# First attention: the turned keys of each head in a tile of 128 rows of its own, zeros in the other rows

### What does this kernel compute?

```python
b, n, _ = x.shape                       # 2, 512
qk = (x @ Wqk_w.T + Wqk_b).reshape(b, n, H, E, 2)      # H = 8, E = 8
q = jnp.transpose(qk[..., 0], (0, 2, 1, 3))
k = jnp.transpose(qk[..., 1], (0, 2, 1, 3))
v = jnp.transpose((x @ Wv_w.T + Wv_b).reshape(b, n, H, E), (0, 2, 1, 3))
scores = jnp.einsum('bhqd,bhkd->bhqk', q, k)
attn = jax.nn.softmax(scores, axis=-1) / HEAD_DIM ** 0.5
out = jnp.einsum('bhsl,bhlv->bhsv', attn, v)
...
x = _layernorm(x + out @ Wo_w.T + Wo_b)
```

### What was edited?

The two tiles `KT` (one for each sequence, four heads in 128 rows) are gone. In their place three tiles `KM` of 4 x 512 take turns among the four groups of heads. `KM[..][:, r, :]` holds the 32 rows of head r, and zeros in its other 96 rows. A turned K stack is now copied out of PSUM in four copies of 32 rows, all on ScalarE, where one copy of 128 rows was made before. Both kinds of score product take all 128 rows of `QT` and of the head's own tile; the zeros drop the other heads. VectorE clears the three tiles once, ahead of its first work. The fourth group reuses the first tile, once its eight steps are through.

```diff
--- before.py
+++ after.py
@@ -117,10 +117,10 @@
 
 
         s0 = ExitStack()
-        QT, KT, Qst, Kst, V0 = [], [], [], [], []
+        QT, Qst, Kst, V0 = [], [], [], []
+        KM = [sb(f"KM{i}", [P, 4, N], F32R, s0) for i in range(3)]
         for b in range(B):
             QT.append(sb(f"QT{b}", [P, 2, N], F32R, s0))
-            KT.append(sb(f"KT{b}", [P, 2, N], F32R, s0))
             Qst.append(sb(f"Qst{b}", [P, TB, H0, STACK], F32R, s0))
             Kst.append(sb(f"Kst{b}", [P, TB, H0, STACK], F32R, s0))
             V0.append(sb(f"V0{b}", [P, TB, H0, 32], F32, s0))
@@ -201,6 +201,7 @@
         pe_q1, pe_k1, pe_v1 = sem("pe_q1"), sem("pe_k1"), sem("pe_v1")
         pe_S1, pe_C1 = sem("pe_S1"), sem("pe_C1")
         act_T = sem("act_T")
+        act_K, dve_zero = sem("act_K"), sem("dve_zero")
         act_W = sem("act_W")
         act_exp = sem("act_exp")
         act_oT = sem("act_oT")
@@ -252,9 +253,11 @@
 
         def stack_read(n):
 
+            if n % 2 == 0:
+                return act_K, 2 * n + 4
             if n in STACKS_ON_VECTOR:
                 return dve_T, STACKS_ON_VECTOR.index(n) + 1
-            return act_T, n + 1 - sum(v < n for v in STACKS_ON_VECTOR)
+            return act_T, n // 2 + 1 - sum(v < n for v in STACKS_ON_VECTOR)
 
         def stack_bank(n):
             return 2 + n if n < 4 else 7
@@ -542,12 +545,12 @@
                     n = 16 * group + m
                     t, r = divmod(m, 4)
                     if m == 0:
-                        pe.wait_ge(*stack_read(2 * group))
                         pe.wait_ge(*stack_read(2 * group + 1))
+                    if m < 4:
+                        pe.wait_ge(act_K, 4 * group + m + 1)
                     if n >= 2:
                         pe.wait_ge(dve_max, n - 1)
-                    rows = slice(32 * r, 32 * r + 32)
-                    nc.tensor.matmul(bank[n % 2], QT[b][rows, g, t * P:(t + 1) * P], KT[b][rows, g, :],
+                    nc.tensor.matmul(bank[n % 2], QT[b][:, g, t * P:(t + 1) * P], KM[group % 3][:, r, :],
                                      start=True, stop=True).then_inc(pe_S, 1)
 
 
@@ -568,12 +571,11 @@
                     pe.wait_ge(act_W, u // 2 + 1)
                 if n >= 2:
                     pe.wait_ge(act_exp, n - 1)
-                rows = slice(32 * i, 32 * i + 32)
                 for kt in range(TB):
                     mm = nc.tensor.matmul(
                         banks[1 + n % 2][:, kt // 2, (kt % 2) * 256:(kt % 2) * 256 + 256],
-                        KT[b][rows, g, kt * P:(kt + 1) * P],
-                        QT[b][rows, g, half * 256:(half + 1) * 256], start=True, stop=True)
+                        KM[u // 2 % 3][:, i, kt * P:(kt + 1) * P],
+                        QT[b][:, g, half * 256:(half + 1) * 256], start=True, stop=True)
                     if kt == TB - 1:
                         mm.then_inc(pe_ST, 1)
                     if kt % 2 == 1 and products:
@@ -899,7 +901,16 @@
             def evacuate_stack(n):
                 act.wait_ge(pe_T, n + 1)
                 b, i = divmod(n, 4)
-                nc.scalar.copy((KT, QT)[i % 2][b][:, i // 2, :], bank[stack_bank(n)]).then_inc(act_T, 1)
+                if i % 2:
+                    nc.scalar.copy(QT[b][:, i // 2, :], bank[stack_bank(n)]).then_inc(act_T, 1)
+                    return
+                if n < 6:
+                    act.wait_ge(dve_zero, n // 2 + 1)
+                else:
+                    act.wait_ge(pe_ST, 8)
+                for r in range(4):
+                    rows = slice(32 * r, 32 * r + 32)
+                    nc.scalar.copy(KM[n // 2 % 3][rows, r, :], bank[stack_bank(n)][rows, :]).then_inc(act_K, 1)
 
             def evacuate_max(group):
                 b, g = divmod(group, 2)
@@ -1098,7 +1109,7 @@
             def evacuate_stack(n):
                 dve.wait_ge(pe_T, n + 1)
                 b, i = divmod(n, 4)
-                nc.vector.tensor_copy((KT, QT)[i % 2][b][:, i // 2, :], bank[stack_bank(n)]).then_inc(dve_T, 1)
+                nc.vector.tensor_copy(QT[b][:, i // 2, :], bank[stack_bank(n)]).then_inc(dve_T, 1)
 
             def maxima(group, products):
                 for m in products:
@@ -1219,6 +1230,8 @@
                 hidden_lo(layer, k)
 
 
+            for group in range(3):
+                nc.vector.memset(KM[group][:].bitcast(F32), 0.0).then_inc(dve_zero, 1)
             for t in range(TB):
                 evacuate_qkv(t)
             stack0()
```

### What did one profiled run look like?

One profiled execution on the slowest core, in us unless ns is written; L12 is line 12 of the kernel. 1 busy time (PEld: TensorE's weight loads), 2 busy tenths in 40 slices (PEclk: granted clock), 3 DMA queues, 4 the chain that ended last, 5 costly groups with the idle time before them and its releaser, 6 DMA issues.

```text
span 604.3 us, 9023 instructions
## 1 busy us (share of the span) xinstructions
PE 578.3 (96%) x3574; PEld 445.8 (74%) x3574; DVE 307.0 (51%) x455; ACT 194.2 (32%) x330; POOL 328.0 (54%) x324
## 2 busy tenths in 40 slices
PE   9989999999999999999999997999996989999996
PEld 6555455478888888888888886888885768888884
DVE  1563661647346454322002659699988345544166
ACT  1134543523222222222000011688877343333000
POOL 2164320101789757667659779256565429877611
PEclk9855765899999999999999999799999879999999
DMA  8210110000354543211112213223222003322112
GB/s 292 75 39 32 36 35 1 1 1 1 109 205 140 152 162 108 82 37 53 53 53 87 74 37 119 70 63 95 56 55 55 1 1 103 91 85 70 53 52 87
DMA packets 24700, 44.14 MB, mean 73 GB/s; under 512 B 2513, under 2 KB 5842, under 8 KB 24658
## 3 DMA queue, kind: packets, MB, share of 16 engines
q1 hardware_dynamic: 20144, 34.50, 19.6%
q10 hardware_dynamic: 4514, 9.05, 4.4%
HBM read 37.25 MB, written 2.10 MB: 65 GB/s over the span
## 4 chain that ended last, share of the span: by engine, by line
PE 70%; issue 13%; POOL 11%; DVE 3%; ACT 2%; POOLq 0%; DVEq 0%; ACTq 0%
PE banks L491 19%; PE banks L493 18%; PE banks L495 14%; PE banks L593 4%; PE banks L573 4%; PE banks L550 3%; PE banks L509 2%; POOL z L368 2%; POOL ring L480 2%; POOL vs L375 2%; PE banks L517 2%; DVE smax L1111 2%; POOL cT L366 1%; POOL rstd L350 1%; PE banks L632 1%
## 5 line engine op out<-in xcount | busy, mean ns | idle before, releaser
L491 PE MATMUL banks<-xh,ring 128*128 128x512 f32 x400 | 160.4, 401 | 3.7 <-issue 3.3
L493 PE MATMUL banks<-xl,ring 128*128 128x512 f32 x400 | 158.5, 396 | 1.1 <-issue 1.1
L480 POOL TENSOR_TENSOR ring<-raw,ring 128x512 fp32r<-128x512 f32 x75 | 100.9, 1345 | 5.9
L491 PEld LDWEIGHTS banks<-xh,ring 128*128 128x128 f32 x400 | 76.9, 192 | 22.0 <-issue 5.3
L493 PEld LDWEIGHTS banks<-xl,ring 128*128 128x128 f32 x400 | 76.9, 192 | 16.4 <-issue 0.5
L476 POOL TENSOR_TENSOR ring<-raw,uscale 128x512 fp32r<-128x512 f32 x42 | 44.6, 1061 | 81.6 <-PE banks L495 53.5
L495 PE MATMUL banks<-xh,ring 128*128 128x512 f32 x224 | 87.2, 389 | 0.0
L491 PE MATMUL banks<-ring,hid 128*128 128x512 f32 x184 | 71.8, 390 | 0.0
L495 PE MATMUL banks<-ring,hid 128*128 128x512 f32 x184 | 71.6, 389 | 0.0
L350 POOL TENSOR_TENSOR rstd<-mv,half 128x1 f32<-128x1 f32 x32 | 19.3, 604 | 94.3 <-DVE mv L1178 93.4
L948 ACT CAST hid<-hf 128x512 fp32r<-128x512 f32 x46 | 28.6, 621 | 113.4 <-DVE hf L1202 74.8
(11 more groups left out here) (127 smaller groups left out, 933.3 us busy)
## 6 DMA issues: line engine op xcount, KB each, us to landing
raw<-units SPq DMA_DIRECT2D x87, 256.0 KB, 2.6
scan<-units ACTq DMA_DIRECT2D x8, 1024.0 KB, 5.8
kbd<-kT SPq DMA_DIRECT2D x32, 128.0 KB, 2.4
x_tok<-x SPq DMA_DIRECT2D x1, 2048.0 KB, 9.5
out<-x_tok SPq DMA_DIRECT2D x8, 256.0 KB, 2.0
xT<-xT SPq DMA_DIRECT2D x4, 256.0 KB, 5.6
xT<-xT SPq DMA_DIRECT2D x2, 512.0 KB, 6.6
bias<-b SPq DMA_DIRECT2D x1, 768.0 KB, 4.4
```

What stands on the lines that cost most here:

```text
L480: nc.gpsimd.tensor_tensor(lo, w, hi.bitcast(F32), ALU.subtract).then_inc(w_ready, 1)
L491: nc.tensor.matmul(psum, sh, mh, start=first, stop=False)
L493: mm = nc.tensor.matmul(psum, sh, ml, start=False, stop=last and sl is None)
```

### How fast was the old version?

| | |
|---|---|
| time, median of 3 runs | 602.23 us (602.15 to 604.55) |
| time of the profiled execution | 606.28 us |
| its span | 604.3 us |
| mean granted TensorE clock | 0.919 |
| TensorE (PE) busy | 578.3 us (96%) |
| VectorE (DVE) busy | 307.0 us (51%) |
| ScalarE (ACT) busy | 194.2 us (32%) |
| GpSimd (POOL) busy | 328.0 us (54%) |

### What did the forecast say?

TensorE at half clock was taken to bound the first attention, its score products using only 32 rows. Full clock saves 24 us, less 6 us for copies, VectorE and ScalarE: 602 - 18 = 584 us, range 574 to 599.

### What happened to the run time?

The kernel now needs 2.9% less time.

The kernel became faster: 584.69 us median (583.74 to 587.04, four runs) against 602.19 us before (601.83 to 604.55), a ratio of 0.9707 with a 95% interval of 0.9668 to 0.9746. That is 17.5 us.

A forecast was written before the change was run, and what follows sets the result against it.

The forecast's parts named there:

- What bounded the kernel: First attention: TensorE bounds it at half speed, clock 0.50 in three stretches, because score products use only 32 rows.
- the fast stretches of the old loop: Two stretches of the first attention's loop: 84 products in 10.5 us, 0.125 us each; 323 at that pace take 40.4 us.
- the 18 of the forecast: Gain expected in the first attention and passed on to the total: 602 - 18 = 584 us.
- the assumption that the clock stays near 2.4 GHz: First attention: scores over all 128 rows keep the clock up; 323 products take 40.4 us, not 64.5, 24 us less.
- the 6 us: Taken off the 24 us for the added K stack copies and for VectorE and ScalarE becoming the limit.
- Four copies for one inside the loop: Each turned K stack costs 1.75 us more at about 0.585 us a copy, 3.5 us for two inside the loop.
- VectorE and ScalarE as the next limit: First attention: 0.688 us per score maxima on VectorE and 1.025 us per exponential on ScalarE then become the limit.
- The clearing of the tiles: Clearing the three key tiles falls into VectorE's idle start, 2.30 of 15.00 us busy.
- The other side: Clock stays at 0.50 and all twelve extra copies (7.0 us) are exposed: about 609 us; slower by over 0.5%: chance 0.12.

### Why was the prediction right, and which of its parts were off?

The prediction was 584 us, faster; the kernel took 584.69 us, and 602.19 before.

**What bounded the kernel.** The prediction said that TensorE bounds the first attention at half its speed although it is busy all the time, because its score products use 32 of the 128 rows. That is the main cause, and runs show it. With everything of the change in place except that the products read 32 rows, the kernel took 602.52 us (603.18 before on the same chip) and the granted clock was 0.50 again in most of the loop; with 64 rows it took 594.81 us, with 128 rows 584.69. Busy time alone isn't what holds the clock up: with all products on the same 32 rows, TensorE was busy for 20.00 of 20.00 us at a clock of 0.50. One reading of the prediction was too short: it took the rows of the score products for what sets the slow stretches apart, but two stretches of the old loop ran at 0.99 (59.5 to 66.5 us) and 0.98 (80 to 83.5 us) with the same products of 32 rows. What lifts the clock there no run shows. Nor do the runs tell the rows of the streamed operand from those of the loaded weights, as all of them change both together. The Trainium skill says in "TensorE: Matmul & The Clock Gate", section "Part 1: The HAM clock gate", that the clock is throttled by default and that activity of the engine releases it. These traces show both levels, 0.50 and 1.00, but they agree only in part: with products of 32 rows a busy share of 100% did not release the clock (20.00 of 20.00 us at 0.50). That half is the default no run here shows.

**Products side by side.** The prediction left out of its sum that products of different rows overlap. In the trace of before, a step of six score products at half clock mostly takes 1.57 us; with 128 rows at half clock it takes 2.01, so 0.44 us is lost, and 1.15 at full clock, so more is gained. At full clock two such steps of the old loop took 0.68 and 1.08 us, so some of the overlap is lost there too. That it has some worth is also shown with all heads on the same 32 rows, where a step took 2.00 us again and the kernel 609.48 us, against 602.52 with each head on its own rows (a part of this difference is the clock, which rose to 0.73 for a while in the latter). In the same page, "TensorE: Matmul & The Clock Gate", section "Part 3: Packing small matmuls — row/col tiling", the Trainium skill advises to place products of few rows in different row groups, so that they run concurrently, and gives a speed-up of 3.07 for four. Here the side by side start is seen (two products at 46.48 us), but most steps gain no more than a factor of 1.28 by it at half clock (2.01 to 1.57 us), less than what the clock is worth to the step with 128 rows (2.01 to 1.15 us).

**The size.** The prediction took the pace of the fast stretches of the old loop for all its products (0.125 us each), which gave 24 us, and took off 6 us for the added copies and for VectorE and ScalarE as the next limits. The pace held, although it came from products side by side: from 60 to 75 us, at a clock of 1.00, the changed kernel runs 122 products in 15.00 us, 0.123 us each. By the first write of the hidden values the changed kernel is 16.3 us ahead, near the 18 of the forecast. But the assumption that the clock stays near 2.4 GHz held only in part: it was 0.59 from 31 to 39 us and 0.57 from 52 to 60 us, which comes to about 13.5 us at half clock (an estimate from these means). So what the 6 us had to cover was in the main something else than foreseen, these falls and two waits for copies, and that the total came within 1 us of the forecast is in part luck. The first fall comes at the end of the first group's maxima, where TensorE waits for VectorE before each pair of products, 0.18 to 0.26 us at a time, and ahead of its wait for the turned maxima (0.77 us, until 35.02 us): the clock is 1.00 up to 32 us and 0.59 from 32 to 34 us. It is there with one copy of a K stack in place of four as well (0.50 from 31 to 39 us); it wasn't foreseen.

**The copies.** Four copies for one inside the loop were put at 3.5 us of ScalarE's time, as a part of the 6 us. With one copy instead (which leaves the tiles of the other three heads zeros), the kernel took 580.37 us, so they cost 4.3 us. The size was near, but the way was another: what shows in the trace is not ScalarE's pace but one wait of TensorE of 2.04 us for a bank that ScalarE is still copying, and a fall of the clock behind it; with one copy the wait was 0.28 us and the clock from 52 to 60 us was 1.00 instead of 0.57. The reuse of the first key tile has a part in that wait: the K stack had been turned by 47.06 us, but ScalarE sat idle for 2.60 us, until 49.34 us, for the first group to be done with the tile. With a fourth tile the four copies (2.38 us) could have ended at about 49.5 us, before TensorE was free at 49.8 us; that is an estimate from these rows, and no run has a fourth tile. With products of 32 rows, at a clock of 0.50 there anyway, the same copies cost nothing measurable.

**VectorE and ScalarE as the next limit.** This was right in places only. In the first group's maxima VectorE was the limit: it now works through 14 of them in 9.00 us without a break, 0.64 us each, where a pair took 1.57 us before. But TensorE's waits for maxima add up to only 1.0 us from 20 to 104 us, and those for exponentials to 0.8.

**The clearing of the tiles.** As forecast, it lies in VectorE's idle start: three clearings of 1.76 us end before 7.66 us, when the first projected values are there to be moved, as before.

**The other side.** The case named for a slower kernel, a clock that stays at 0.50 and all the added copies exposed (about 609 us), didn't come about with 128 rows. With the change in place but products of 32 rows the clock did stay low, and there the copies weren't exposed either (602.52 us).

What stays open is why the clock falls near 32 us, as no run altered that stretch by itself, and why it rose for a while in the old loop.

### What carries over to other kernels?

Read the granted clock beside the busy share: an engine that is busy all the time at 0.50 has half its speed to win back, and padding the contraction with zeros to all rows can win it at no cost in columns; what it cost here was the four copies for one, 4.3 us. Small products packed side by side in row groups are worth keeping only if what they gain exceeds what the clock loses; compare a step at both clocks, and between the same neighbours. After such a change look for the waits that are left: in this kernel a wait of 2.04 us was followed by some 7 us at half clock, which were gone when the wait was 0.28 us.

### What did the runs show of the hardware that was not expected?

- The number of rows in use acts by degrees on the time spent at half clock: mean clocks of 0.929, 0.958 and 0.983 in the profiled executions with 32, 64 and 128 rows. The level itself is one of two in each case, 0.50 or 1.00; the stretches between are those in which it changes.
- Rows whose key operand is zero count: 96 of the 128 rows of the key tile hold zeros, and the clock stays up all the same (1.00 from 60 us on). With one copy for each K stack three of the four key tiles are zeros throughout, and it is 1.00 from 52 to 60 us.
- ScalarE's copy of 512 columns takes 577 ns for 32 rows and 586 ns for 128, so copying a tile in four pieces of rows took four times as long (2.38 us).
- At the same half clock most steps of six score products took 1.57 us with heads in row groups of their own and 2.01 us with 128 rows; 128 rows at full clock took 1.15 us.
